# Two layer norms applied by ScalarE, and a sign in one operation, in a fused adaLN block

## The chip, the cores and the metric

The kernel runs on one core of a Trainium2 chip. The metric is the device time of one execution in microseconds; the time before is the median of three runs. The core has five engines with queues of their own that meet only at semaphores: TensorE (matrix products and transposes), VectorE, ScalarE, GpSimd and SyncE, which here only starts DMAs.

## The reference, cut to what matters

The reference is one transformer block on 16 sequences of 256 tokens with 128 features, with a modulation per sequence made from a condition vector:

```
h   = layernorm(x) * (1 + ca) + sa                 # first norm
q   = silu(h @ wq);  k = sigmoid(h @ wk);  v = h @ wv;  f = 1 - k
s   = sign(f - 0.5);  theta = pi * cumsum(s)       # cos(theta) flips by the sign
out = gla_scan(q*cos, k*cos, v, log f) * sigmoid(h @ wg1 @ wg2)
out = layernorm(out) * norm_w                      # second norm
x   = x + ga * (out @ wo)
h   = layernorm(x) * (1 + cb) + sb                 # third norm
x   = x + gb * moe(h)                              # 8 experts, top 2, relu
```

A layer norm is (x - mean) / sqrt(var + 1e-5) over the 128 features of a token. The scan decays its state by f at each step, with the sign of f - 0.5 as a rotation by pi: the signed decay is -f, and f where f is exactly 0.5.

## The kernel before

The 4096 tokens are worked in eight groups of 512 (four token tiles of 128). A round g runs three stages for three groups at once: the front of group g+1 (first norm, projections, decays), the attention of group g and the experts of group g-1. The rounds are written as one round ahead (g = -1), a first round with attention (g = 0), a hardware loop of three passes with two rounds in each pass, and two rounds that drain the pipeline. Every engine has a program of its own with the same loop.

The order of work within a round is written out by hand: `ORDER` for the loop, `FIRST_ORDER` and `LAST_ORDER` for the ends. It is a list of steps such as ("mix", 0), ("spread", 5), ("norm2", 0). Every engine walks the list and issues its own part of each step, so an engine's queue follows the list, and semaphores do the rest. A wait blocks whatever stands behind it in the same queue.

The scan is done in log steps. `level 1` to `level 7` multiply products of decays into q and k (L667, L676) and make 128x128 blocks of scores; `cross` and `mix` multiply them with v into pC. `og` (L687) takes the result out of PSUM times the gate. Then come the statistics (L543, L549) on VectorE, and `inverse_deviation` (L321) on GpSimd: it adds eps to the variance and raises it to -0.5 (`rstd`, L326, all four tiles in one 128x4 operation). `normalized` (L552) on VectorE subtracts the mean and multiplies by rstd, one operation per token tile. It makes `xn` (first norm), `on` (second, step "norm2") and `x2n` (third, step "norm3"). TensorE transposes each result (L765). ScalarE copies the transposed `on` to `onT` (L441), or applies the modulation to the transposed `xn` and `x2n` (L384).

The expert stage multiplies in split precision: ScalarE rounds `weighted` to `w_hid_hi` (L466), and the rests `w_hid_lo` are made half on GpSimd (L362) and half on VectorE (L719, steps "rest"); TensorE's products "down" need all of them. `weigh` (L714) multiplies the hidden layer with the scores that the product `spread` lays out. `res` (L724) is the last operation of VectorE's round.

The decay's sign is two operations of VectorE, L640 (`sgn` = 2 where f is 0.5, else 0) and L642 ((sgn - 1) * f).

Of the kernel before, what the change touches and what calls it, by code (L numbers as in the profile page):

```python
# [5 lines left out]
ALU = mybir.AluOpType  # L6
ACT = mybir.ActivationFunctionType
# [5 lines left out]
P = 128  # L13
# [43 lines left out]
def adaln_block_kernel(nc, x, wq, wk, wv, wo, wg1, wg2, norm_w, Wg, W1, b1, W2, b2, c, wmod, out):  # L57
# [12 lines left out]

    B, T, D = x.shape
    E, _, H = W1.shape
    GROUP = 512
    NG = B * T // GROUP
    NB = GROUP // T
    NT = GROUP // P
# [9 lines left out]
    with ExitStack() as ctx:  # L86
        def sb(name, shape, dt=F32):
            return ctx.enter_context(nc.sbuf_tensor(name, shape, dt))
# [4 lines left out]
        def sems(name, n):  # L93
            return [sem(f"{name}{i}") for i in range(n)]
# [13 lines left out]
        minus_half = sb("minus_half", [P, NT])  # L108
        eps4 = sb("eps4", [P, NT])
        first_wins = sb("first_wins", [P, NT * E])  # L110
        w_in = sb("w_in", [D, 4, D])
# [31 lines left out]
        mean_var = sb("mean_var", [P, 3, NT, 2])  # L143
        var_eps, rstd = sb("var_eps", [P, 3, NT]), sb("rstd", [P, 3, NT])
        xn, on, x2n, og = (sb(n, [P, NT, D]) for n in ("xn", "on", "x2n", "og"))
        hT, onT = sb("hT", [D, GROUP]), sb("onT", [D, GROUP])
        hT_hi, hT_lo = sb("hT_hi", [D, GROUP], F32R), sb("hT_lo", [D, GROUP], F32R)
        q_sig, qraw, f, sgn = (sb(n, [D, GROUP]) for n in ("q_sig", "qraw", "f", "sgn"))
        qk = sb("qk", [D, 2, GROUP])
# [31 lines left out]

        stats_done, aggr_done, eps_added, rstd_ready = (
            sems(n, 3) for n in ("stats_done", "aggr_done", "eps_added", "rstd_ready"))
        (xn_ready, xn_ps, hT_ready, hT_hi_ready, hT_lo_ready, q_ps, k_ps, f_ready, q_sig_ready, q_ready, sgn_ready, a_ready,
         og_ready, on_ready, on_ps, onT_ready, out_ps, x2_ready, x2n_ready, x2n_ps, h2T_ready, h2_hi_ready,
         h2_lo_ready, logit_ps, lead_ready, s12_ready, score_sum, score_hi_ready, score_ready,
         score_ps, sT_ready, cross_ps, cross_copied, mix_ps, wog_ready, sum_taken, back_ps, res_ready) = map(sem, (
            "xn_ready", "xn_ps", "hT_ready", "hT_hi_ready", "hT_lo_ready", "q_ps", "k_ps", "f_ready", "q_sig_ready", "q_ready", "sgn_ready",
            "a_ready", "og_ready", "on_ready", "on_ps", "onT_ready", "out_ps", "x2_ready", "x2n_ready", "x2n_ps",
# [35 lines left out]
        def start_ahead(eng, by_group, by_expert=()):  # L225
            for s in by_group:
                eng.sem_inc(s, 1)
            for s in by_expert:
                eng.sem_inc(s, E)
# [64 lines left out]
        def _(pool):  # L294
            pool.memset(ident[:], 0.0)
            pool.memset(ones[:], 1.0)
            pool.memset(minus_half[:], -0.5)
            pool.memset(eps4[:], EPS)
            pool.memset(b2_in[:], 0.0)
            pool.memset(score_parts[:].bitcast(F32), 0.0)  # L300
# [20 lines left out]
            def inverse_deviation(i, now):  # L321

                pool.wait_ge(aggr_done[i], now)
                pool.tensor_tensor(var_eps[:, i], mean_var[:, i, :, 1], eps4[:], ALU.add).then_inc(eps_added[i], 1)  # L324
                pool.wait_ge(eps_added[i], now)
                pool.tensor_tensor(rstd[:, i], var_eps[:, i], minus_half[:], ALU.pow).then_inc(rstd_ready[i], 1)  # L326

            def one_round(g, par, front, attention, experts):
# [35 lines left out]
                if isinstance(g, int) and g == 0:  # L364
                    pool.wait_ge(setup_act, ACT_SETUP[f"gates{B // 4 - 1}"])

            start_ahead(pool, [eps_added[0], eps_added[1], eps_added[2], *rstd_ready, hT_lo_ready, wog_ready],
                        [rest_ready[0]])
# [3 lines left out]
        def _(act):  # L372
            act.dma_start(wmod_sb[:], wmod.rearrange("k (j d) -> k j d", d=D)).then_inc(cond_loaded, 16)
            start_ahead(act, [hT_ready, hT_hi_ready, f_ready, q_sig_ready, *vg_copied, level_copied[6], level_copied[7], cross_copied,
                              onT_ready, h2T_ready, h2_hi_ready, s12_ready, sT_ready, sum_taken],
                        [*hid_ready, rounded])
# [3 lines left out]
            def modulated(out_tile, ps, which, g):  # L380

                for b in range(NB):
                    s = slice(b * T, (b + 1) * T)
                    last = act.activation(out_tile[:, s], ps[:, s], ACT.Identity,  # L384
                                          scale=modT[:, 2 * which + 1, bass.ds(g * NB + b, 1)],
                                          bias=modT[:, 2 * which, bass.ds(g * NB + b, 1)])
                return last

            def one_round(g, par, front, attention, experts):
                ahead, now, before, older = done(g + 1), done(g), done(g - 1), done(g - 2)  # L390
                for step, i in steps(front, attention, experts):
# [43 lines left out]
                    elif step == "cross":  # L435
                        act.wait_ge(cross_ps, now)
                        act.activation(ct[:], pB[:, 0:NB * P].rearrange("p (b t) -> p b t", b=NB),
                                       ACT.Copy).then_inc(cross_copied, 1)
                    elif step == "norm2":
                        act.wait_ge(on_ps, now)  # L440
                        act.activation(onT[:], pD[:], ACT.Copy).then_inc(onT_ready, 1)  # L441
                    elif step == "norm3":
                        act.wait_ge(x2n_ps, now)
                        wait_expert(act, up_ps[HH - 1], E - 1, older)
# [42 lines left out]
        def _(dve):  # L487
            start_ahead(dve, [*stats_done, *aggr_done, xn_ready, q_ready, sgn_ready, a_ready, og_ready, on_ready,
                              x2_ready, x2n_ready, h2_lo_ready, lead_ready, score_sum, score_hi_ready, score_ready,
                              *level_copied[:6], *carried.values(), *route_step.values(), res_ready],  # L490
# [60 lines left out]

            def normalized(i, out_tile, src, now):  # L552
                dve.wait_ge(rstd_ready[i], now)
                for t in range(NT):
                    last = dve.tensor_scalar(out_tile[:, t], src[:, t], mean_var[:, i, t, 0:1],  # L555
                                             rstd[:, i, t:t + 1], ALU.subtract, ALU.mult)
                return last
# [63 lines left out]
            def one_round(g, par, front, attention, experts):  # L621
                ahead, now, before, older = done(g + 1), done(g), done(g - 1), done(g - 2)
                first = isinstance(g, int) and g == 0
                for step, i in steps(front, attention, experts):
# [3 lines left out]
                    elif step == "norm1":  # L628
                        normalized(0, xn, x_sb[:, 1 - par], ahead).then_inc(xn_ready, 1)
                        if isinstance(g, int) and g == -1:  # L630
# [6 lines left out]
                    elif step == "decays":  # L637

                        dve.wait_ge(f_ready, ahead)
                        dve.tensor_scalar(sgn[:], f[:], 0.5, 2.0, ALU.is_equal, ALU.mult).then_inc(sgn_ready, 1)  # L640
                        dve.wait_ge(sgn_ready, ahead)
                        dve.scalar_tensor_tensor(decay[0][:], sgn[:], 1.0, f[:], ALU.subtract, ALU.mult).then_inc(a_ready, 1)  # L642
                        dve.wait_ge(q_ready, ahead)
# [41 lines left out]
                    elif step == "mix":  # L685
# [4 lines left out]
                        statistics(1, og, now)  # L690
                    elif step == "norm2":
                        normalized(1, on, og, now).then_inc(on_ready, 1)
                    elif step == "out":
# [5 lines left out]
                        statistics(2, x2[:, par], now)  # L699
                    elif step == "norm3":  # L700
                        normalized(2, x2n, x2[:, par], now).then_inc(x2n_ready, 1)
                    elif step == "h2_lo":
# [248 lines left out]
```

## Time and profile before

| | |
|---|---|
| time, median of 3 runs | 455.11 us (454.3 to 455.4) |
| span of the profiled execution | 450.7 us, 6444 instructions |
| time less span | 4.4 us |
| TensorE busy | 377.6 us (84%) |
| VectorE busy | 357.6 us (79%), 832 operations |
| ScalarE busy | 229.2 us (51%), 386 operations |
| GpSimd busy | 153.9 us (34%), 152 operations |
| chain that ended last | TensorE 39%, VectorE 37%, issue 11%, GpSimd 7%, ScalarE 4% |
| mean granted clock of TensorE | 0.920 |

The profiled execution is shown by its span, from the first to the last instruction; its own time is not measured apart, and the runs' median lies 4.4 us above the span. A busy share is an average over the span. The chain follows the work that ended last back from the end, at each step to what released it; "issue" is time in which an engine waited for nothing that the profile shows, and a "q" behind an engine's name is its sequencer. In the rows PE is TensorE, PEld its weight load, DVE is VectorE, ACT ScalarE, POOL GpSimd and SP SyncE; out<-in are the program's tiles.

### The profile page before, as it was taken

How to read it: one execution, taken by the hardware profiler on the slowest of the kernel's cores; microseconds unless marked ns; L12 is line 12 of the kernel's file. 1: busy time of each engine (PE TensorE's matmuls, PEld its weight loads, DVE VectorE, ACT ScalarE, POOL GpSimd, SP SyncE). 2: the span in 40 equal slices, each digit the busy share in tenths (PEclk: the TensorE clock that was granted, in tenths of full speed). 3: DMA queues.
4: the chain of work that ended last, by engine and by line, in shares of the span. 5: the costliest groups of instructions: out<-in, count | busy, mean ns of one | idle time of the engine just before them, and what ended most of it. 6: DMA issues, size and time to landing. Idle time of an engine off the chain costs nothing.

```text
span 450.7 us, 6444 instructions
## 1 busy us (share of the span) xinstructions
PE 377.6 (84%) x1961; PEld 307.3 (68%) x1961; DVE 357.6 (79%) x832; ACT 229.2 (51%) x386; POOL 153.9 (34%) x152
## 2 busy tenths in 40 slices
PE   4647779997999885997999886998999889977894
PEld 3536669776777664776777675876787678755672
DVE  3583366989999894889999894988999899797583
ACT  1521234575556553475556453475556556444672
POOL 2450250454035321354035331353125432233252
PEclk9975666999999897999999897998999899989999
DMA  7200000000000001000100001000010000000000
GB/s 212 94 0 1 0 24 2 0 2 0 24 24 2 1 1 49 0 0 0 31 16 0 1 0 49 0 0 0 12 35 0 0 1 23 1 0 1 25 1 23
DMA packets 11451, 7.40 MB, mean 16 GB/s; under 512 B 744, under 2 KB 10784, under 8 KB 11424
## 3 DMA queue, kind: packets, MB, share of 16 engines
q1 hardware_dynamic: 11280, 6.72, 5.0%
q10 hardware_dynamic: 144, 0.39, 0.2%
q8 instruction: 8, 0.13, 0.1%
q14 instruction: 19, 0.16, 0.1%
HBM read 5.01 MB, written 2.10 MB: 16 GB/s over the span
## 4 chain that ended last, share of the span: by engine, by line
PE 39%; DVE 37%; issue 11%; POOL 7%; ACT 4%; DVEq 1%; POOLq 0%; ACTq 0%
PE sum_ps L734 8%; PE pC L734 8%; PE hid_ps L734 6%; DVE x2n L555 5%; PE pA L734 5%; POOL w_hid_lo L362 5%; DVE qk L667 4%; DVE w_hid_lo L719 3%; DVE weighted L714 3%; PE pB L734 3%; PE pD L734 2%; DVE stat L543 2%; PE spread_ps L734 2%; DVE decay L562 2%; POOL rstd L326 2%
## 5 line engine op out<-in xcount | busy, mean ns | idle before, releaser
L362 POOL TENSOR_TENSOR w_hid_lo<-weighted,w_hid_hi 128x512 fp32r<-128x512 f32 x64 | 91.0, 1430 | 148.0 <-ACT w_hid_hi L466 147.8
L461 ACT ACTIVATE hid<-hid_ps,b1T 128x512 f32<-128x512 f32 x128 | 83.1, 682 | 38.0 <-DVE weighted L714 25.4
L466 ACT ACTIVATE w_hid_hi<-weighted 128x1024 fp32r<-128x1024 f32 x64 | 67.1, 1060 | 46.3 <-DVE weighted L714 31.3
L714 DVE TENSOR_TENSOR weighted<-hid,spread_ps 128x1024 f32<-128x1024 f32 x64 | 77.6, 1212 | 11.1 <-PE spread_ps L734 7.4
L719 DVE TENSOR_TENSOR w_hid_lo<-weighted,w_hid_hi 128x512 fp32r<-128x512 f32 x64 | 61.9, 994 | 2.4 <-ACT w_hid_hi L466 2.3
L734 PE MATMUL sum_ps<-w_hid_hi,w_hi 128*128 128x512 f32 x128 | 53.8, 421 | 5.7 <-DVE w_hid_lo L719 2.9
L734 PE MATMUL hid_ps<-h_hi,w_hi 128*128 128x512 f32 x128 | 56.2, 439 | 0.9 <-ACT hid L461 0.8
L734 PE MATMUL hid_ps<-h_hi,w_lo 128*128 128x512 f32 x128 | 51.8, 405 | 0.0
L734 PE MATMUL hid_ps<-h_lo,w_hi 128*128 128x512 f32 x128 | 51.7, 404 | 0.0
L734 PE MATMUL sum_ps<-w_hid_hi,w_lo 128*128 128x512 f32 x128 | 51.1, 399 | 0.0
L734 PE MATMUL sum_ps<-w_hid_lo,w_hi 128*128 128x512 f32 x128 | 51.1, 399 | 0.0
L667 DVE TENSOR_TENSOR qk<-qk,decay 128x512 f32<-128x512 f32 x48 | 36.2, 754 | 11.2 <-PE pC L734 6.5
L324 POOL TENSOR_TENSOR var_eps<-mean_var,eps 128x4 f32<-128x4 f32 x24 | 4.8, 199 | 90.3 <-DVE mean_var L549 90.0
L734 PEld LDWEIGHTS sum_ps<-w_hid_hi,w_hi 128*128 128x128 f32 x128 | 24.6, 192 | 15.8 <-POOL w_hid_lo L362 8.1
L734 PE MATMUL spread_ps<-sT,pick 72*128 72x512 f32 x64 | 27.8, 434 | 4.2 <-DVE weighted L714 3.5
L734 PEld LDWEIGHTS hid_ps<-h_hi,w_hi 128*128 128x128 f32 x128 | 25.1, 196 | 5.8 <-ACT hid L461 2.4
L734 PEld LDWEIGHTS hid_ps<-h_hi,w_lo 128*128 128x128 f32 x128 | 24.9, 194 | 6.1
L734 PEld LDWEIGHTS sum_ps<-w_hid_hi,w_lo 128*128 128x128 f32 x128 | 24.3, 190 | 5.7
L326 POOL TENSOR_TENSOR rstd<-var_eps,minus_half 128x4 f32<-128x4 f32 x24 | 27.2, 1133 | 1.9
L734 PEld LDWEIGHTS hid_ps<-h_lo,w_hi 128*128 128x128 f32 x128 | 25.1, 196 | 3.8
L734 PEld LDWEIGHTS sum_ps<-w_hid_lo,w_hi 128*128 128x128 f32 x128 | 24.6, 192 | 4.3
L734 PE MATMUL pD<-qk 128*96 128x64 f32 (+1 forms) x128 | 17.3, 284 | 10.4 <-DVE qk L667 10.4
(179 smaller groups left out, 712.3 us busy)
## 6 DMA issues: line engine op xcount, KB each, us to landing
x_sb<-in_L_attn_x_dram SPq DMA_DIRECT2D x8, 256.0 KB, 3.0
out_dram<-res SPq DMA_DIRECT2D x8, 256.0 KB, 2.3
w_sb<-in_L_ffn_W_dram SPq DMA_DIRECT2D x1, 1024.0 KB, 6.8
wmod_sb<-in_L_wmod_dram ACTq DMA_DIRECT2D x1, 384.0 KB, 3.3
wg_sb<-in_L_attn_wg_dram SPq DMA_DIRECT2D x2, 64.0 KB, 3.4
w_in<-in_L_attn_wq_dram SPq DMA_DIRECT2D x1, 64.0 KB, 2.6
w_in<-in_L_attn_wk_dram SPq DMA_DIRECT2D x1, 64.0 KB, 2.2
w_in<-in_L_attn_wv_dram SPq DMA_DIRECT2D x1, 64.0 KB, 2.3
```

The lines of the kernel that those rows point to most:

```text
L324: pool.tensor_tensor(var_eps[:, i], mean_var[:, i, :, 1], eps4[:], ALU.add).then_inc(eps_added[i], 1)
L326: pool.tensor_tensor(rstd[:, i], var_eps[:, i], minus_half[:], ALU.pow).then_inc(rstd_ready[i], 1)
L362: pool.tensor_tensor(w_hid_lo[:, i % 2, 0], weighted[:, i % 2, 0], w_hid_hi[:, i % 2, 0].bitcast(F32), ALU.subtract).then_inc(rest_ready[0 ...
L461: act.activation(hid[:, i % 2, j], hid_ps[j][:], ACT.Relu, bias=b1T[:, i * HH + j:i * HH + j + 1]).then_inc(hid_ready[j], 1)
L466: act.activation(w_hid_hi[:, i % 2], weighted[:, i % 2], ACT.Copy).then_inc(rounded, 1)
L543: last = dve.bn_stats(stat[:, i, t], src[:, t])
L555: last = dve.tensor_scalar(out_tile[:, t], src[:, t], mean_var[:, i, t, 0:1], rstd[:, i, t:t + 1], ALU.subtract, ALU.mult)
L562: return dve.tensor_tensor(decay[m + 1][:], pair[:, :, 0], pair[:, :, 1], ALU.mult)
L667: dve.tensor_tensor(part_view, part_view, over.unsqueeze(3).to_broadcast([D, 2, blocks, m]), ALU.mult).then_inc(carried[i + 1], 1)
L714: dve.tensor_tensor(weighted[:, i % 2], hid[:, i % 2], spread_ps[:].unsqueeze(1).to_broadcast([P, HH, GROUP]), ALU.mult).then_inc(weighted ...
L719: dve.tensor_tensor(w_hid_lo[:, i % 2, 1], weighted[:, i % 2, 1], w_hid_hi[:, i % 2, 1].bitcast(F32), ALU.subtract).then_inc(rest_ready[1], 1)
L734: return pe.matmul(o, lhsT, rhs, start=start, stop=stop)
```

## The change

ScalarE applies the second and third norm: for each token tile it computes rstd * x + shift with shift = -mean * rstd, as one activation with a scale and a bias per token. GpSimd makes the shift: it takes the negated mean beside the variance, and multiplies by rstd behind it. The first norm stays on VectorE, with the same GpSimd steps except the last. In the queue of ScalarE the new operations stand at the steps "norm2" and "norm3", ahead of the wait for the transposes that were there. The decay becomes one operation, (f == 0.5) - f. The semaphores on_ready and x2n_ready are now raised by ScalarE, sgn_ready goes and shift_ready comes.

```diff
@@ GpSimd
             pool.memset(eps4[:], EPS)
+            pool.memset(zero4[:], 0.0)
...
                 pool.wait_ge(aggr_done[i], now)
-                pool.tensor_tensor(var_eps[:, i], mean_var[:, i, :, 1], eps4[:], ALU.add).then_inc(eps_added[i], 1)
+                pool.tensor_tensor(var_eps[:, i], mean_var[:, i, :, 1], eps4[:], ALU.add)
+                pool.tensor_tensor(minus_mean[:, i], zero4[:], mean_var[:, i, :, 0], ALU.subtract).then_inc(eps_added[i], 1)
                 pool.wait_ge(eps_added[i], now)
                 pool.tensor_tensor(rstd[:, i], var_eps[:, i], minus_half[:], ALU.pow).then_inc(rstd_ready[i], 1)
+                if i > 0:
+                    pool.wait_ge(rstd_ready[i], now)
+                    pool.tensor_tensor(shift[:, i], minus_mean[:, i], rstd[:, i], ALU.mult).then_inc(shift_ready[i], 1)
@@ ScalarE
+            def normalized(i, out_tile, src, now):
+
+                act.wait_ge(shift_ready[i], now)
+                for t in range(NT):
+                    last = act.activation(out_tile[:, t], src[:, t], ACT.Identity,
+                                          scale=rstd[:, i, t:t + 1], bias=shift[:, i, t:t + 1])
+                return last
...
                     elif step == "norm2":
+                        normalized(1, on, og, now).then_inc(on_ready, 1)
                         act.wait_ge(on_ps, now)
...
                     elif step == "norm3":
+                        normalized(2, x2n, x2[:, par], now).then_inc(x2n_ready, 1)
                         act.wait_ge(x2n_ps, now)
@@ VectorE
-            start_ahead(dve, [*stats_done, *aggr_done, xn_ready, q_ready, sgn_ready, a_ready, og_ready, on_ready,
-                              x2_ready, x2n_ready, h2_lo_ready, lead_ready, score_sum, score_hi_ready, score_ready,
+            start_ahead(dve, [*stats_done, *aggr_done, xn_ready, q_ready, a_ready, og_ready,
+                              x2_ready, h2_lo_ready, lead_ready, score_sum, score_hi_ready, score_ready,
...
                         dve.wait_ge(f_ready, ahead)
-                        dve.tensor_scalar(sgn[:], f[:], 0.5, 2.0, ALU.is_equal, ALU.mult).then_inc(sgn_ready, 1)
-                        dve.wait_ge(sgn_ready, ahead)
-                        dve.scalar_tensor_tensor(decay[0][:], sgn[:], 1.0, f[:], ALU.subtract, ALU.mult).then_inc(a_ready, 1)
+                        dve.scalar_tensor_tensor(decay[0][:], f[:], 0.5, f[:], ALU.is_equal, ALU.subtract).then_inc(a_ready, 1)
...
-                    elif step == "norm2":
-                        normalized(1, on, og, now).then_inc(on_ready, 1)
...
-                    elif step == "norm3":
-                        normalized(2, x2n, x2[:, par], now).then_inc(x2n_ready, 1)
```

## Rows read from the trace of the kernel before

**Rows 1.** The page, busy time of each engine, its share and its instructions.
```profile
PE 377.6 (84%) x1961; PEld 307.3 (68%) x1961; DVE 357.6 (79%) x832; ACT 229.2 (51%) x386; POOL 153.9 (34%) x152
```
**Rows 2.** The chain of waits at the first jump: start us, us, what.
```profile
168.49 0.06 DVEq L235
168.55 2.77 issue
...
171.38 3.01 issue
```
**Rows 3.** Timeline of VectorE at two borders of groups: start us, us, engine, line.
```profile
120.92 0.68 DVE L724 TENSOR_TENSOR res<-spread_ps,x 128x512 f32<-128x512 f32 x1
...
143.60 0.69 DVE L687 SCALAR_TENSOR_TENSOR og<-pC,gate 128x512 f32<-128x512 f32 x1 [0.96 <-PE pC L734]
...
168.41 0.68 DVE L724 TENSOR_TENSOR res<-spread_ps,x 128x512 f32<-128x512 f32 x1
...
198.64 0.69 DVE L687 SCALAR_TENSOR_TENSOR og<-pC,gate 128x512 f32<-128x512 f32 x1 [0.96 <-PE pC L734]
```
**Rows 4.** DMA queues, 168.6 to 269.7 us (one pass): packets, MB, share.
```profile
q14 instruction: 5, 0.04, 0.1%
```
**Rows 5.** DMA queues, 168.6 to 176 us, then 219 to 221 us.
```profile
q14 instruction: 3, 0.02, 0.9%
...
q14 instruction: 1, 0.01, 1.7%
```
**Rows 6.** Timeline of ScalarE behind the first jump.
```profile
167.99 1.38 ACT L461 ACTIVATE hid<-hid_ps,b1T 128x512 f32<-128x512 f32 x2 [0.82 <-PE hid_ps L734]
```
**Rows 7.** DMA queues, 67 to 168.5 us (the first pass).
```profile
q8 instruction: 5, 0.08, 0.3%
```
**Rows 8.** Timeline of each engine at the second norm of one group.
```profile
145.69 0.20 POOL L324 TENSOR_TENSOR var_eps<-mean_var,eps 128x4 f32<-128x4 f32 x1 [0.22 <-DVE mean_var L549]
145.97 1.01 POOL L326 TENSOR_TENSOR rstd<-var_eps,minus_half 128x4 f32<-128x4 f32 x1
...
145.81 2.01 ACT L466 ACTIVATE w_hid_hi<-weighted 128x1024 fp32r<-128x1024 f32 x2
...
147.01 3.04 DVE L555 TENSOR_SCALAR on<-og,mean_var,rstd 128x128 f32<-128x128 f32 x4 [0.29 <-POOL rstd L326]
...
150.11 1.11 PE L765 MATMUL pD<-ident,on 128*128 128x128 f32 x4 [1.90 <-DVE on L555]
```
**Rows 9.** Timeline of VectorE and ScalarE at the third norm of two groups.
```profile
159.29 2.52 DVE L555 TENSOR_SCALAR x2n<-x,mean_var,rstd 128x128 f32<-128x128 f32 x4
...
159.54 0.40 ACT L424 ACTIVATE v<-pA 128x256 f32<-128x256 f32 x1
162.70 1.02 ACT L384 ACTIVATE h2T<-pB,modT 128x256 f32<-128x256 f32 x2 [2.77 <-PE pB L765]
...
259.49 3.50 DVE L555 TENSOR_SCALAR x2n<-x,mean_var,rstd 128x128 f32<-128x128 f32 x4
...
260.95 0.40 ACT L424 ACTIVATE v<-pA 128x256 f32<-128x256 f32 x1
```
**Rows 10.** Groups by shape: busy us, mean ns | idle before, releaser.
```profile
L384 ACT ACTIVATE h2T<-pB,modT 128x256 f32<-128x256 f32 x16 | 8.2, 561 | 22.7 <-PE pB L765 22.7
...
L441 ACT ACTIVATE onT<-pD 128x512 f32<-128x512 f32 x8 | 4.8, 597 | 23.6 <-PE pD L765 23.6
...
L461 ACT ACTIVATE hid<-hid_ps,b1T 128x512 f32<-128x512 f32 x128 | 83.1, 682 | 38.0 <-DVE weighted L714 25.4 <-PE hid_ps L734 12.1
...
L555 DVE TENSOR_SCALAR xn<-x_sb,mean_var,rstd 128x128 f32<-128x128 f32 x32 | 8.8, 336 | 1.4 <-POOL rstd L326 1.4
```
**Rows 11.** Timeline of TensorE behind the second norm of two groups.
```profile
154.48 0.40 PE L734 MATMUL spread_ps<-sT,pick 72*128 72x512 f32 x1
...
205.15 0.66 PE L765 MATMUL pD<-ident,on 128*128 128x128 f32 x4 [1.91 <-DVE on L555]
...
208.18 0.39 PE L734 MATMUL spread_ps<-sT,pick 72*128 72x512 f32 x1
```

More of the change, by code:

```diff
@@ L109, in adaln_block_kernel @@
         eps4 = sb("eps4", [P, NT])
+        zero4 = sb("zero4", [P, NT])
         first_wins = sb("first_wins", [P, NT * E])
@@ L143, in adaln_block_kernel @@
         mean_var = sb("mean_var", [P, 3, NT, 2])
-        var_eps, rstd = sb("var_eps", [P, 3, NT]), sb("rstd", [P, 3, NT])
+        var_eps, rstd, minus_mean, shift = (sb(n, [P, 3, NT]) for n in ("var_eps", "rstd", "minus_mean", "shift"))
         xn, on, x2n, og = (sb(n, [P, NT, D]) for n in ("xn", "on", "x2n", "og"))
@@ L147, in adaln_block_kernel @@
         hT_hi, hT_lo = sb("hT_hi", [D, GROUP], F32R), sb("hT_lo", [D, GROUP], F32R)
-        q_sig, qraw, f, sgn = (sb(n, [D, GROUP]) for n in ("q_sig", "qraw", "f", "sgn"))
+        q_sig, qraw, f = (sb(n, [D, GROUP]) for n in ("q_sig", "qraw", "f"))
         qk = sb("qk", [D, 2, GROUP])
@@ L180, in adaln_block_kernel @@
             ["cond", "wg1", "mod", "wg12", "gate_rows"] + [f"gates{i}" for i in range(B // 4)])}
-        stats_done, aggr_done, eps_added, rstd_ready = (
-            sems(n, 3) for n in ("stats_done", "aggr_done", "eps_added", "rstd_ready"))
-        (xn_ready, xn_ps, hT_ready, hT_hi_ready, hT_lo_ready, q_ps, k_ps, f_ready, q_sig_ready, q_ready, sgn_ready, a_ready,
+        stats_done, aggr_done, eps_added, rstd_ready, shift_ready = (
+            sems(n, 3) for n in ("stats_done", "aggr_done", "eps_added", "rstd_ready", "shift_ready"))
+        (xn_ready, xn_ps, hT_ready, hT_hi_ready, hT_lo_ready, q_ps, k_ps, f_ready, q_sig_ready, q_ready, a_ready,
          og_ready, on_ready, on_ps, onT_ready, out_ps, x2_ready, x2n_ready, x2n_ps, h2T_ready, h2_hi_ready,
@@ L187, in adaln_block_kernel @@
          score_ps, sT_ready, cross_ps, cross_copied, mix_ps, wog_ready, sum_taken, back_ps, res_ready) = map(sem, (
-            "xn_ready", "xn_ps", "hT_ready", "hT_hi_ready", "hT_lo_ready", "q_ps", "k_ps", "f_ready", "q_sig_ready", "q_ready", "sgn_ready",
+            "xn_ready", "xn_ps", "hT_ready", "hT_hi_ready", "hT_lo_ready", "q_ps", "k_ps", "f_ready", "q_sig_ready", "q_ready",
             "a_ready", "og_ready", "on_ready", "on_ps", "onT_ready", "out_ps", "x2_ready", "x2n_ready", "x2n_ps",
@@ L365, in one_round @@
                     pool.wait_ge(setup_act, ACT_SETUP[f"gates{B // 4 - 1}"])
-            start_ahead(pool, [eps_added[0], eps_added[1], eps_added[2], *rstd_ready, hT_lo_ready, wog_ready],
+            start_ahead(pool, [eps_added[0], eps_added[1], eps_added[2], *rstd_ready, *shift_ready[1:], hT_lo_ready, wog_ready],
                         [rest_ready[0]])
@@ L374, in _ @@
             start_ahead(act, [hT_ready, hT_hi_ready, f_ready, q_sig_ready, *vg_copied, level_copied[6], level_copied[7], cross_copied,
-                              onT_ready, h2T_ready, h2_hi_ready, s12_ready, sT_ready, sum_taken],
+                              onT_ready, on_ready, x2n_ready, h2T_ready, h2_hi_ready, s12_ready, sT_ready, sum_taken],
                         [*hid_ready, rounded])
@@ L550, in statistics, with normalized @@
                 last.then_inc(aggr_done[i], 1)
-            def normalized(i, out_tile, src, now):
-                dve.wait_ge(rstd_ready[i], now)
+            def normalized(out_tile, src, now):
+                dve.wait_ge(rstd_ready[0], now)
                 for t in range(NT):
-                    last = dve.tensor_scalar(out_tile[:, t], src[:, t], mean_var[:, i, t, 0:1],
-                                             rstd[:, i, t:t + 1], ALU.subtract, ALU.mult)
+                    last = dve.tensor_scalar(out_tile[:, t], src[:, t], mean_var[:, 0, t, 0:1],
+                                             rstd[:, 0, t:t + 1], ALU.subtract, ALU.mult)
                 return last
@@ L628, in one_round @@
                     elif step == "norm1":
-                        normalized(0, xn, x_sb[:, 1 - par], ahead).then_inc(xn_ready, 1)
+                        normalized(xn, x_sb[:, 1 - par], ahead).then_inc(xn_ready, 1)
                         if isinstance(g, int) and g == -1:
```

## The prediction, made before the changed kernel was run

> **What bounds the kernel now.** I read the page first. TensorE is busy for 84% of the span, VectorE for 79%, ScalarE for 51%, GpSimd for 34% [rows 1]; none is full, so the time is a chain of hand-overs. The chain of waits came next. In steady state a group takes some 47 us, and VectorE and TensorE pass the chain back and forth. Two things in it concern the change. At the end of a loop pass (two groups) the chain has nothing but VectorE's sequencer: the branch at 168.49, then 2.77 and 3.01 us of "issue" [rows 2]. And at the second and third norm it runs through "on" and "x2n" on VectorE.
>
> The timeline prices the jump. From "res" (last operation of a group) to "og" of the next it takes 143.60 - 120.92 = 22.68 us inside a pass, and 198.64 - 168.41 = 30.23 us over the jump [rows 3]. The difference, 7.55 us, holds the two stalls and TensorE's slow restart behind them. Three passes make two jumps: 15.1 us.
>
> **What the jump waits for.** A pass brings five packets on the queue that carries these engines' code, 0.04 MB in all, so 8 KB each [rows 4]. Three of them come right behind the jump and one at 219 to 221 us, in the middle of the pass [rows 5]. In the program a pass has 285 instructions on VectorE (operations, waits, counters, the branch). A single one, the loop's first, runs between the two stalls [rows 2], so the second stall must be for another packet. About 128 instructions later comes the packet at 219 to 221. I read a packet as 128 instructions, then, and place the loop: 1 instruction in a first block, 128, 128, and 28 in a fourth, where entering each block fetches the next. With the one fetched ahead that is five blocks, and at the jump the first two are gone. ScalarE has about 165 instructions in a pass in the program, in two blocks and one ahead; behind the same jump it shows no gap but 0.82 us for a product of TensorE [rows 6]. So at least three blocks stay, and not five. TensorE's own queue brings five packets in the first pass [rows 7] and none in the later ones, so its store keeps far more than the neighbours of the running block. I take four for VectorE.
>
> **The change, part by part.**
>
> *VectorE's instructions.* In the loop "on" and "x2n" (four operations each) and the sign (one) go, in two groups: 18 of 285, and 267 remain (their waits ride on operations). Ahead of the loop go three start counts (on_ready, x2n_ready, sgn_ready), one sign in the first round and nine operations in the second: 13. So the loop begins with 14 instructions in its first block instead of 1, fills the second, and ends with the 125th of the third (14 + 128 + 125 = 267). With the one ahead that makes four blocks, where there were five. If four are kept, the jump finds its target, both stalls go, and the jump costs what an inner boundary costs: -15.1 us. The other bound is nothing. In between, the first stall stays and the second hides behind the 14 instructions: -3.01 us at each jump. I take -15.1. What is late next is what the inner boundary shows: VectorE, TensorE and ScalarE busy in the same order.
>
> [...]
>
> *Norm 2 moves to ScalarE.* In the group of rows 8 rstd ends at 145.97 + 1.01 = 146.98. "on" then takes 3.04 us on VectorE, to 150.05, beside GpSimd's w_hid_lo. ScalarE finishes its second w_hid_hi at 145.81 + 2.01 = 147.82 and idles until the transposes. The new operations stand exactly there. Their nearest form is L384, 128x256 with pointer scale and bias: 561 ns [rows 10], and 1.02 us for a pair [rows 9], so starts 0.46 apart. Half the columns take off 0.10 (597 ns for 512 in "onT", 0.40 for 256 in "v" [rows 9, 10]): starts 0.36 apart, 0.46 for the last, 3 x 0.36 + 0.46 = 1.54 us. Bounds: 4 x 0.30 = 1.2 us as plain copies ("v" less 0.10), and 4 x 0.68 = 2.73 us by the 682 ns of L461 [rows 10]. So "on" ends at 147.82 + 1.54 = 149.36 instead of 150.05: -0.69.
>
> *GpSimd's additions.* minus_mean before rstd and shift behind it cost like var_eps, 0.20 us each [rows 8], the shift 0.08 more for its wait. The shift is there at about 147.5, still ahead of ScalarE's 147.82: nothing. GpSimd's next w_hid_lo starts 0.5 us later; TensorE reaches the product that needs it only after "spread" at 154.48 [rows 11]. Without that cover it costs 0.5 us per norm.
>
> *Norm 3 moves.* ScalarE ends its last "v" at 159.54 + 0.40 = 159.94, VectorE "x2n" at 159.29 + 2.52 = 161.81 [rows 9]. Queued behind "v" the four end at 159.94 + 1.54 = 161.48: -0.33, on top of the -0.69 that everything ahead gained. Two groups later "v" ends at 261.35 and "x2n" at 262.99 [rows 9]: 262.89, -0.10. So 1.02 in three groups and 0.79 in four (I count the last attention round among these): 3.1 + 3.2 = 6.2 us. Round 0, with other neighbours, I set to nothing, between -1 and +0.6.
>
> *What waits behind.* On ScalarE relu 7 stood behind the transposes of "on" before and still does; "final" likewise at norm 3. On VectorE rest 4, rest 5 and weigh 6 come forward and now meet GpSimd's w_hid_lo; TensorE wants weigh 6 about 2 us after it is ready. h2_lo will wait for ScalarE instead of VectorE.
>
> *The sign.* One operation and one hand-over go on VectorE, which now gets there early: nothing on the path.
>
> [...]
>
> **Sum.** -15.1 - 6.2 = -21.3 us. The span is 450.7 us and the median of the runs 455.1, so 4.4 us lie around the span and stay: 455.1 - 21.3 = 433.8.
>
> **TensorE's clock.** The wait before the transposes of "on" is 1.9 us in every group, but in five of seven the granted clock then falls to 1.2 GHz. From the transposes to "spread" it takes 154.48 - 150.11 = 4.37 us where it fell and 208.18 - 205.15 = 3.03 us where it stayed [rows 8, 11]: 1.34 us per fall. The wait shrinks to 1.2 us. I count nothing; bounds -6.7 (no fall) and +2.7 us (two more).
>
> **The rivals.**
> 1. [...] Time: 455.1 - 6.2 = 448.9, chance 0.18. With the second stall hidden behind the 14 instructions: 448.9 - 6.0 = 442.9, chance 0.12.
> 2. *ScalarE becomes the late one and the kernel slower.* At 0.68 us per tile and no overlap "on" ends at 147.82 + 2.73 = 150.55, 0.5 later than now, and "x2n" another 0.9 to 1.1: 1.5 per group, 7 x 1.5 = 10.5 us, 465.6 with the jump as it is. It decides from 0.56 us per tile, where norm 2 gains nothing. Against: 561 ns belong to twice the columns, and pairs overlap. Chance 0.05.
> 3. *The norms' gain is given back* to TensorE's order (down 6 waits for GpSimd's later w_hid_lo, before the transposes of "x2n") and the jump stays: 454 to 456. Chance 0.05.
>
> **How the numbers follow.** Forecast 0.60; by itself 427 to 438 (clock bounds and tile price). The range for 8 in 10 takes in the jump that stays, with some spread of its own: 427 to 451. A measurement of this kernel cannot tell 0.3% (1.4 us) from no change. Faster: 0.60 + 0.30, less 0.02 for small losses that add up, 0.88; same 0.06; slower 0.06.
>
> **What would show it.** Right: no 2.8 us stretch behind the branch, "res" to "og" near 22.7 us at every boundary, two code packets per pass or fewer; "on" and "x2n" on ScalarE at about 1.5 us for four, ending 0.7 and 0.8 to 1.0 us earlier counted from "og"; VectorE's busy time down by some 45 us (about 6 per group [rows 8, 9]), with little effect of its own. Wrong: a stall behind the branch (then 443 or 449), tiles of 0.56 us or more, "h_lo" later than now.

## The result: 423.8 us, and the profile after

The changed kernel takes 423.81 us (median of 4 runs, 422.88 to 424.92); the kernel before takes 454.71 us beside it (4 runs, 454.12 to 455.4). The ratio is 0.9335, interval 0.9299 to 0.937: 30.9 us less, where 21.3 were forecast.

The page of the changed kernel: busy time, then the clock that TensorE was granted in 40 slices, in tenths of full speed.

```profile
PE 361.7 (85%) x1961; PEld 293.6 (69%) x1961; DVE 328.5 (78%) x760; ACT 252.7 (60%) x450; POOL 170.9 (40%) x193
...
PEclk9975656999999999999999999999999999999999
```

VectorE has 29.1 us less than in [rows 1], ScalarE 23.5 more. From the eighth slice on the clock is at 9 in every slice; its mean rose from 0.920 to 0.950. The traces give the clock as a share of full speed. Products of 512 columns start 0.43 us apart where it is 0.50 (`before`, 178.79 to 180.50 us) and 0.23 us apart where it is 1.00 (170.22 to 170.92 us). At 0.50 that is 1.2 columns per ns; the 1.2 and 2.4 GHz of the prediction and the expectations are an estimate from it, with one column taken for a tick.

The jump first. The timeline of VectorE at the two borders of [rows 3]:

```profile
119.65 0.68 DVE L734 TENSOR_TENSOR res<-spread_ps,x 128x512 f32<-128x512 f32 x1
...
142.61 0.69 DVE L701 SCALAR_TENSOR_TENSOR og<-pC,gate 128x512 f32<-128x512 f32 x1 [0.96 <-PE pC L744]
...
164.95 0.68 DVE L734 TENSOR_TENSOR res<-spread_ps,x 128x512 f32<-128x512 f32 x1
165.55 0.69 DVE L668 TENSOR_TENSOR at<-pB,ident 128x512 f32<-128x512 f32 x1
...
188.13 0.69 DVE L701 SCALAR_TENSOR_TENSOR og<-pC,gate 128x512 f32<-128x512 f32 x1 [0.96 <-PE pC L744]
```

Inside a pass 142.61 - 119.65 = 22.96 us, over the jump 188.13 - 164.95 = 23.18, where it was 30.23. The loop's first operation, `at`, follows `res` at once. The DMA queues of the second and third pass (165 to 347 us) have no row for the queue q14 of [rows 4] any more:

```profile
## 3 DMA queue, kind: packets, MB, share of 16 engines
q1 hardware_dynamic: 4224, 2.10, 4.1%
```

The second norm of the group of [rows 8], on all engines:

```profile
144.81 2.03 ACT L482 ACTIVATE w_hid_hi<-weighted 128x1024 fp32r<-128x1024 f32 x2
...
145.14 1.01 POOL L329 TENSOR_TENSOR rstd<-var_eps,minus_half 128x4 f32<-128x4 f32 x1
...
146.23 0.41 POOL L332 TENSOR_TENSOR shift<-minus_mean,rstd 128x4 f32<-128x4 f32 x1
...
146.75 1.63 ACT L399 ACTIVATE on<-og,shift,rstd 128x128 f32<-128x128 f32 x4
...
148.43 0.66 PE L775 MATMUL pD<-ident,on 128*128 128x128 f32 x4 [1.23 <-ACT on L399]
...
151.47 0.40 PE L744 MATMUL spread_ps<-sT,pick 72*128 72x512 f32 x1
```

The third norm of that group, on ScalarE:

```profile
156.52 0.40 ACT L438 ACTIVATE v<-pA 128x256 f32<-128x256 f32 x1
156.78 1.66 ACT L399 ACTIVATE x2n<-x,shift,rstd 128x128 f32<-128x128 f32 x4
```

`x2n` follows `v` at once, as forecast. `on` takes 1.63 us on ScalarE and starts when its second w_hid_hi ends. TensorE waits 1.23 us instead of 1.90, its four transposes take 0.66 us instead of 1.11, and from them to `spread` it takes 3.04 us instead of 4.37 [rows 11]: here the clock did not fall (1.00 from 148.43 to 151.90 us).

The profiled execution of before was shorter than the median, so the kernel before was profiled once more (told below), and that profile is compared here. The time from `og` to the end of `on`, from there to `x2`, and from `x2` to the end of `x2n`, each summed over the seven groups behind the first (us, then busy time by engine). The kernel before, profiled again:

```profile
sum 45.25, PE 32.27 PEld 23.70 DVE 42.65 ACT 25.90 POOL 33.68; mean PE 4.61 PEld 3.39 DVE 6.09 ACT 3.70 POOL 4.81
...
sum 24.11, PE 23.04 PEld 20.09 DVE 16.35 ACT 18.13 POOL 0.00; mean PE 3.29 PEld 2.87 DVE 2.34 ACT 2.59 POOL 0.00
...
sum 56.56, PE 49.74 PEld 37.74 DVE 53.29 ACT 25.01 POOL 33.90; mean PE 7.11 PEld 5.39 DVE 7.61 ACT 3.57 POOL 4.84
```

The changed kernel:

```profile
sum 40.34, PE 32.15 PEld 23.67 DVE 36.74 ACT 36.40 POOL 32.34; mean PE 4.59 PEld 3.38 DVE 5.25 ACT 5.20 POOL 4.62
...
sum 18.41, PE 17.36 PEld 14.18 DVE 8.28 ACT 13.10 POOL 8.38; mean PE 2.48 PEld 2.03 DVE 1.18 ACT 1.87 POOL 1.20
...
sum 50.45, PE 43.98 PEld 33.90 DVE 45.92 ACT 40.01 POOL 34.69; mean PE 6.28 PEld 4.84 DVE 6.56 ACT 5.71 POOL 4.96
```

The stage in the middle is the telling one. No instruction on its path was changed, and it lost 5.70 us. With the two jumps (30.30 + 30.26 = 60.56 us from `res` to `og` there, 23.18 + 23.16 = 46.34 here) the differences are -14.2, -4.9, -5.7 and -6.1, in all -30.9; the spans, 453.5 and 423.2, differ by 30.3. The other 0.6 us are small losses elsewhere.

### The profile page after: what moved, and what is told of

Read it like the earlier page. It is cut to its first block, busy times and chain, and to the rows that moved or that the text cites. A ratio compares the mean times of both kernels' runs of the same rounds, so it can differ in the third digit from the quotient of the medians.

```text
span 423.2 us, 6478 instructions
## 1 busy us (share of the span) xinstructions
PE 361.7 (85%) x1961; PEld 293.6 (69%) x1961; DVE 328.5 (78%) x760; ACT 252.7 (60%) x450; POOL 170.9 (40%) x193
## 4 chain that ended last, share of the span: by engine, by line
PE 43%; DVE 28%; ACT 14%; issue 11%; POOL 2%; DVEq 1%; POOLq 0%; ACTq 0%
PE sum_ps L744 10%; PE pC L744 8%; PE hid_ps L744 7%; DVE weighted L724 6%; DVE qk L681 6%; PE pA L744 4%; PE pB L744 3%; ACT w_hid_hi L482 3%; ACT on L399 3%; ACT x2n L399 3%; DVE stat L559 2%; PE pD L744 2%; PE spread_ps L744 2%; DVE at L698 2%; DVE w_hid_lo L729 2%
## 5 line engine op out<-in xcount | busy, mean ns | idle before, releaser
L368 POOL TENSOR_TENSOR w_hid_lo<-weighted,w_hid_hi 128x512 fp32r<-128x512 f32 x64 | 94.4, 1485 | 118.1 <-ACT w_hid_hi L482 118.1
L729 DVE TENSOR_TENSOR w_hid_lo<-weighted,w_hid_hi 128x512 fp32r<-128x512 f32 x64 | 70.0, 1112 | 7.4 <-ACT w_hid_hi L482 6.9
L744 PE MATMUL hid_ps<-h_hi,w_hi 128*128 128x512 f32 x128 | 55.0, 430 | 0.8 <-ACT hid L477 0.7
L744 PE MATMUL hid_ps<-h_lo,w_hi 128*128 128x512 f32 x128 | 50.6, 395 | 0.0
L681 DVE TENSOR_TENSOR qk<-qk,decay 128x512 f32<-128x512 f32 x48 | 41.1, 855 | 11.6 <-PE pC L744 6.1
L355 POOL TENSOR_TENSOR hT_lo<-hT,hT_hi 128x512 fp32r<-128x512 f32 x8 | 10.3, 1291 | 45.6 <-ACT hT_hi L418 45.6
L329 POOL TENSOR_TENSOR rstd<-var_eps,minus_half 128x4 f32<-128x4 f32 x24 | 26.1, 1089 | 1.9
```

The lines of the kernel that those rows point to most:

```text
L355: pool.tensor_tensor(hT_lo[:], hT[:], hT_hi[:].bitcast(F32), ALU.subtract).then_inc(hT_lo_ready, 1)
L368: pool.tensor_tensor(w_hid_lo[:, i % 2, 0], weighted[:, i % 2, 0], w_hid_hi[:, i % 2, 0].bitcast(F32), ALU.subtract).then_inc(rest_ready[0 ...
L681: dve.tensor_tensor(part_view, part_view, over.unsqueeze(3).to_broadcast([D, 2, blocks, m]), ALU.mult).then_inc(carried[i + 1], 1)
L729: dve.tensor_tensor(w_hid_lo[:, i % 2, 1], weighted[:, i % 2, 1], w_hid_hi[:, i % 2, 1].bitcast(F32), ALU.subtract).then_inc(rest_ready[1], 1)
L744: return pe.matmul(o, lhsT, rhs, start=start, stop=stop)
```

## The experiments

Each kernel ran beside the kernel before, in three sessions (four experiments in each) on three chips; its medians there were 453.95, 454.61 and 454.86 us. Between kernels of different sessions up to about 1 us can be the session's.

### Is it the place of VectorE's loop?

```diff
+                for _ in range(8):
+                    dve.sem_inc(spare, 1)
                 dve.wait_ge(setup_act, ACT_SETUP["w_in_hi"])
```

The kernel before, with this edit:

> The kernel before, with eight counter increments more on VectorE ahead of its loop, in the 2.7 us that it waits for the rounded weights in the setup; nothing else changes, so the loop keeps its 285 instructions and only begins eight places later: 121, 128 and 36 instructions in three blocks of 128 instead of 1, 128, 128 and 28 in four. Theory 'place in the code store': the stalls at both jumps go, and the time falls by 2 x 7.05 = 14.1 us, from 454.7 to about 440.6 (438 to 442.5), with res to og at some 23 us over the jump and no code packets behind the branch. Rival 'fewer instructions or less VectorE work': the place does not matter, the time stays at 454.5 to 455.5.

Measured: 438.56 us (437.56 to 440.24), ratio 0.968 [0.964, 0.972]. The timeline of VectorE at the first jump:

```profile
168.64 0.68 DVE L727 TENSOR_TENSOR res<-spread_ps,x 128x512 f32<-128x512 f32 x1
169.28 0.69 DVE L657 TENSOR_TENSOR at<-pB,ident 128x512 f32<-128x512 f32 x1
...
191.78 0.69 DVE L690 SCALAR_TENSOR_TENSOR og<-pC,gate 128x512 f32<-128x512 f32 x1 [0.96 <-PE pC L737]
```

23.14 us over the jump, no code packet in the pass. Eight instructions more, none of them in the loop, made the kernel 15.4 us faster. So the stall goes without one instruction or operation less on VectorE; only the place of the loop was changed.

The changed kernel with the same eight increments, and with sixteen:

> The changed kernel with the same eight increments ahead of VectorE's loop: its 267 instructions then lie 6, 128, 128 and 5 in four blocks, where they lay 14, 128 and 125 in three. Theory 'place in the code store': the stalls come back at both jumps, with code packets in every pass; 6 instructions run ahead of the second stall. 423.8 + 12 to 15 = 436 to 439 us. Rival 'fewer instructions': 267 stay short of what the store holds, 423.5 to 425 us.

> The changed kernel with sixteen increments: 126, 128 and 13 in three blocks. Theory 'place in the code store': no stall again, 423 to 425 us, although there are more instructions ahead of the loop than with eight. Rival 'more instructions ahead are what costs': 438 us or more.

Measured: 432.83 us (430.05 to 434.09), 0.953 [0.947, 0.958], and 423.01 us (422.1 to 423.44), 0.932 [0.928, 0.936]. Eight bring the stall back, sixteen take it away. With eight, the chain at the first jump, then the code queue of that pass:

```profile
163.59 0.06 DVEq L237
163.65 3.56 issue
```

```profile
q14 instruction: 5, 0.04, 0.1%
```

Five packets again, but one long stall per jump (3.56 us, 3.25 at the second jump) and not two, so it cost 9.8 us and not 12 to 15. That is the split that rival 1 had: the instructions ahead of the second stall hide most of it. Ahead of VectorE's fourth operation behind the jump 0.88 us of "issue" are left (0.73 at the second jump), where the kernel with sixteen has none.

One increment alone in the kernel before:

> The kernel before with one counter increment more on VectorE ahead of its loop: the loop's first instruction, which was the last of a block of 128, becomes the first of the next, and the 285 lie 128, 128 and 29 in three blocks. Theory 'place in the code store', with the block borders counted right: 438 to 440 us, as with eight increments. Rival 'the count of the borders is off by one or more': the stalls stay, 454 to 455.5 us.

Measured: 439.74 us (438.99 to 441.14), 0.968 [0.964, 0.973]. One instruction is worth 15.1 us, and the borders were counted to the instruction. The queue q14 moves 19 packets in the whole execution of each of the three profiles whose loop lies in four blocks, and 9 in each of the eleven whose loop lies in three. One increment on VectorE took ten packets off it, so it carries VectorE's code; whether it carries ScalarE's, no run shows.

The 128 can be estimated from the runs too, if a stall means a fourth block of B instructions. Before, the loop's first instruction is the last of its block: one increment ended the stall. In the changed kernel the loop begins 13 instructions earlier, with 14 in its first block, and its 267 did not stall, so 14 + 2B is at least 267. With eight increments there were 6 and it stalled, so 6 + 2B is below 267. B lies between 127 and 130. The five packets of the pass of [rows 4] agree (`before`, stretches of 0.25 us): three start in 169.50 to 169.75, 172.50 to 172.75 and 175.00 to 175.25 us, behind the branch; one in 219.50 to 219.75, when VectorE was at the loop's 125th instruction, with the 130th, the first of the third block, at 220.50; one in 258.25 to 258.50, during the 249th, where the fourth block begins with the 258th. The last two run 5 and 9 instructions ahead of their border; that entering a block fetches the one behind it is a reading of this. How many blocks the store keeps, and which, no run shows by itself; that it keeps four, one of them fetched ahead, remains a reading that fits all fourteen profiles.

The queue q8 moves 8 packets in the kernel before, five of them in the first pass [rows 7] and none from 164 to 392 us; with the transposes added on TensorE alone (the filled first round, below) it moves 9, so it carries TensorE's code. What its store keeps no run shows beyond that.

### How far is a profile's span from the runs' median?

The kernel before, unchanged:

> The kernel before, unchanged, for its own span beside its own time. The profiled execution of before had a span of 450.7 us, while its runs take 454.1 to 455.4; of the changed kernel time and span of one execution lie 1.7 us apart. Theory 'the profiled execution was a quick one': the span is 452.4 to 453.7 here, 1.7 us below the time, and TensorE's clock falls at the second norm in more groups than five of seven, or stays low longer. Rival 'more time lies around the span of this kernel': span 450.7, time 455.

Measured: 455.19 us at a span of 453.5, so 1.7 us lie around the span, as in the changed kernel (424.92 and 423.2). The runs of before in the three sessions show the same 1.7 us; their spans go from 450.5 (mean clock 0.920) to 454.0 (0.905). The execution that the prediction was read from had one of the shortest. The granted clock between the end of `on` and `x2` in two groups, in that execution and then in this one (window, its length, busy times and counts, clock, DMA):

```profile
103.83:106.52 2.69, 2.63 (x17) 2.12 (x18) 2.34 (x5) 1.94 (x4) 0.00 (x0) 1.00 0.00 0
...
205.10:207.78 2.68, 2.63 (x17) 2.12 (x18) 2.33 (x3) 1.93 (x4) 0.00 (x0) 1.00 0.00 0
```

```profile
103.85:107.46 3.61, 3.55 (x16) 3.08 (x17) 2.34 (x5) 2.73 (x5) 0.00 (x0) 0.67 0.00 0
...
206.55:210.16 3.61, 3.55 (x16) 3.11 (x17) 2.34 (x5) 2.73 (x5) 0.00 (x0) 0.63 0.00 0
```

Two groups that had kept 1.00 fell here, to 0.67 and 0.63; five of seven groups fell in that execution, all seven in this one. The wait ahead of them is as long in both executions (1.90 to 1.91 us, and 1.90 to 1.92); which groups fall differs from one to the next.

### Which part of the change feeds the clock?

Four kernels start from the kernel before with VectorE's loop in three blocks (438.56 and 439.74 us above, in other sessions). The second norm alone on ScalarE; the third alone; the sign alone. The cut shows the first; GpSimd's new steps come along in it and in the second, with the shift of that norm only:

```diff
@@ VectorE, step norm2
-                        normalized(1, on, og, now).then_inc(on_ready, 1)
@@ ScalarE, step norm2
+                        normalized(1, on, og, now).then_inc(on_ready, 1)
```

> Only the second norm on ScalarE, third norm and sign as before; VectorE's loop (277 instructions) begins so that it lies in three blocks, as in the kernel before with eight increments (438.56 us), against which this stands. Theory 'clock': norm 2 gives 7 x 0.70 = 4.9 us of its own, and since TensorE's wait before the transposes of on falls from 1.9 to 1.2 us, its clock stays at 2.4 GHz in every group; four to seven falls of 1.34 us give 5.4 to 9.4 us more: 424.5 to 428.5 us, mean granted clock 0.95. Rival 'norm 2 only by its own length': 433 to 434.5 us, clock 0.93 as there.

> Only the third norm on ScalarE, second norm and sign as before, VectorE's loop again in three blocks; against 438.56 us. Theory 'clock sits at norm 2': the falls stay, and norm 3 gives 0.1 to 0.5 us per group, 1 to 4 us in all: 434.5 to 437.5 us, mean clock 0.93. Rival 'the gain beyond the prediction came from norm 3': 429 to 432 us.

> Only the sign in one operation, VectorE's loop (283 instructions) in three blocks; against 438.56 us. Theory: off the path, 437.8 to 439.3 us. Rival 'one operation of 0.41 us and one hand-over less in each of eight groups': 435 us.

Measured: 427.86 us (427.14 to 430.34), 0.942 [0.939, 0.944]; 438.9 us (436.83 to 440.73), 0.967 [0.962, 0.972]; 438.13 us (437.72 to 439.36), 0.965 [0.962, 0.968]. The second norm is worth 10.7 us, of which its own length explains 4.9. In its profiled execution, the slowest of five, the clock fell all the same in the last of the seven groups, behind a wait of 1.20 us (`on` to `x2`, as above):

```profile
378.45:381.96 3.51, 2.77 (x13) 2.54 (x14) 1.20 (x3) 1.75 (x3) 1.20 (x1) 0.68 0.00 0
```

The six others kept 1.00, behind waits of 1.19 to 1.23 us. So falls were rarer behind the shorter wait, one in seven groups against five and seven in seven, and not ruled out. The sign is worth nothing. The third norm alone misses its expectation. The first and the third stage, summed as above, of the kernel with one increment and then of this one:

```profile
sum 45.23, PE 32.26 PEld 23.70 DVE 42.62 ACT 25.96 POOL 33.62; mean PE 4.61 PEld 3.39 DVE 6.09 ACT 3.71 POOL 4.80
...
sum 56.13, PE 49.20 PEld 37.31 DVE 53.20 ACT 25.08 POOL 33.60; mean PE 7.03 PEld 5.33 DVE 7.60 ACT 3.58 POOL 4.80
```

```profile
sum 46.26, PE 32.19 PEld 23.68 DVE 42.59 ACT 25.93 POOL 34.64; mean PE 4.60 PEld 3.38 DVE 6.08 ACT 3.71 POOL 4.95
...
sum 54.10, PE 48.01 PEld 36.77 DVE 46.22 ACT 35.63 POOL 36.51; mean PE 6.86 PEld 5.25 DVE 6.60 ACT 5.09 POOL 5.22
```

The third norm's stage gains 2.0 us, but GpSimd's `minus_mean` stands ahead of rstd at the second norm too, where VectorE now waits 0.15 us longer per group: 1.0 us back. What is left, 1.0, these medians cannot tell from nothing.

The fourth kernel leaves both norms on VectorE and gives TensorE something to do in its wait; the transposed identity is overwritten by the transposes of `on`:

```diff
+                        pe.wait_ge(level_copied[6], now)
+                        for t in range(NT):
+                            pe.transpose(pD[:, t * P:(t + 1) * P], ident[:], ident[:])
                         pe.wait_ge(on_ready, now)
-                        pe.wait_ge(level_copied[6], now)
```

> Both norms and the sign as before, VectorE's loop in three blocks (eight increments); in addition TensorE transposes the identity four times into the same PSUM tile just ahead of its wait for on, where its result is overwritten. on comes no earlier than before. Theory 'clock': TensorE's idle time there falls from 1.9 to about 1.2 us, the clock stays at 2.4 GHz, and 438.56 falls by 5 to 8 us to 430.5 to 433.5 us, mean clock 0.95. Rival 'the length of the norm alone': 438 to 440 us.

Measured: 431.55 us (430.24 to 432.57), 0.949 [0.946, 0.952]; 7.0 and 8.2 us below its two bases. TensorE at the second norm, then the three stages as above:

```profile
148.72 0.60 PE L856 MATMUL pD<-ident 128*128 128x128 f32 x4
150.80 0.66 PE L768 MATMUL pD<-ident,on 128*128 128x128 f32 x4 [1.47 <-DVE on L558]
```

```profile
sum 45.24, PE 35.37 PEld 27.24 DVE 42.66 ACT 25.91 POOL 33.62; mean PE 5.05 PEld 3.89 DVE 6.09 ACT 3.70 POOL 4.80
...
sum 18.44, PE 17.36 PEld 14.16 DVE 16.34 ACT 13.09 POOL 0.00; mean PE 2.48 PEld 2.02 DVE 2.33 ACT 1.87 POOL 0.00
...
sum 53.33, PE 44.93 PEld 34.52 DVE 52.78 ACT 29.34 POOL 32.53; mean PE 6.42 PEld 4.93 DVE 7.54 ACT 4.19 POOL 4.65
```

`on` comes no earlier (45.24 and 45.25), and yet the second stage is as short as in the changed kernel, and the third loses 3.23 us. The granted clock is 1.00 in every group of all three stages. That is the clock alone: 24.11 - 18.44 + 56.56 - 53.33 = 8.9 us. What is left is the norms: 45.24 - 40.34 = 4.9 us for the second, 53.33 - 50.45 = 2.9 for the third.

The same from the other side, in the changed kernel:

```diff
+                        act.wait_ge(shift_ready[1], now)
+                        for t in range(2):
+                            act.activation(extra[:, t], og[:, t], ACT.Identity,
+                                           scale=rstd[:, 1, t:t + 1], bias=shift[:, 1, t:t + 1])
                         normalized(1, on, og, now).then_inc(on_ready, 1)
```

> The changed kernel with two extra tile operations on ScalarE ahead of the second norm (og into a tile that nothing reads), so on ends 0.72 us later, about where it ended before the change, and TensorE waits 1.9 us for it again. The jump stays cheap: VectorE's code is untouched. Theory 'clock': 7 x 0.72 = 5.0 us of its own, and the falls come back in four to seven groups at 1.34 us, 5.4 to 9.4 us more: 434 to 438.5 us, mean granted clock 0.91 to 0.93. Rival 'the clock stays high for another reason (less VectorE work, no stalls)': 428 to 429.5 us, clock 0.95.

Measured: 439.69 us (438.5 to 440.59), 0.967 [0.963, 0.971], mean clock 0.926. 15.9 us are lost for operations of 5 us, 1.2 more than the expectation allowed. TensorE at the second norm, and the sum of the second stage:

```profile
152.67 1.11 PE L780 MATMUL pD<-ident,on 128*128 128x128 f32 x4 [1.98 <-ACT on L400]
```

```profile
sum 24.10, PE 23.05 PEld 20.41 DVE 2.93 ACT 17.19 POOL 2.94; mean PE 3.29 PEld 2.92 DVE 0.42 ACT 2.46 POOL 0.42
```

The wait is 1.98 us again, the clock falls in six of the seven groups (from 248.49 to 251.08 us it stays at 1.00 behind the same wait), and the stage is back at 24.10. VectorE has its short queue and no stall here, so neither was what kept the clock up. Of the 15.6 us between the two spans the first stage holds 5.3, the second and third 8.5; the rest lies outside the three.

### A faster version

In the changed kernel's first attention round the clock is low for most of 26 to 74 us (mean 0.58). Two edits: transposes of the identity ahead of TensorE's waits in that round alone, and then, with 8 transposes instead of 20 ahead of level 2, GpSimd's two large operations cut in eight.

```diff
+                        if zero and i >= 2:
+                            keep_busy(spread_ps, 20 if i == 2 else 4)
                         pe.wait_ge(carried[i], now)
...
-                        pool.tensor_tensor(w1_lo[:], w1_sb[:], w1_hi[:].bitcast(F32), ALU.subtract)
+                        for e in range(E):
+                            last = pool.tensor_tensor(w1_lo[:, e], w1_sb[:, e], w1_hi[:, e].bitcast(F32), ALU.subtract)
```

> The changed kernel, with transposes of the identity on TensorE, whose results nothing reads, ahead of its waits in the first attention round: 20 before level 2, 4 before each of the levels 3 to 7 and the cross product, 8 before the transposes of on, 3 before the product out and 6 before the transposes of x2n. From about 26 to 74 us the changed kernel's clock is at 1.2 GHz nearly throughout, after an idle stretch of 5.14 us; a level's eight matmuls take 1.97 us there and 1.05 to 1.11 us ahead of it. Theory 'clock': it stays high, the six levels give 5 to 6 us, the rest of the round 2 to 4: 414 to 418 us, mean clock 0.99. Rival 'the fill delays the chain and wakes nothing': 424 to 428 us.

> As the kernel with the filled first round, but with 8 transposes instead of 20 before level 2, and GpSimd's two operations w1_lo and w2_lo (128x2048, 4.5 us each) each cut in eight. Beside the first of them VectorE's qk takes 5.05 us instead of 0.69, beside the second its decay takes 2.77 instead of 0.68. Theory 'VectorE waits for one whole operation of GpSimd': beside a piece of 0.57 us it waits at most that, which gives 3.5 us at the first and 1 to 1.5 at the second: 409 to 414 us. Rival 'both engines share a rate': VectorE's operations are slowed all the same, 414 to 418 us as with the fill alone.

Measured: 419.51 us (418.4 to 420.52), 0.924 [0.920, 0.929], and 417.62 us (416.4 to 417.98), 0.919 [0.914, 0.923]. That is 4.3 and 6.2 us below the changed kernel's 423.81 (1.0 and 1.5%), which ran in another session, and both miss their expectation; the second lies in the range of its rival. In the filled round the clock stays up 5 us longer and then falls all the same (windows as above, 4 us each; the changed kernel, then the filled one):

```profile
24.00:28.00 4.00, 0.27 (x1) 0.27 (x2) 4.00 (x3) 0.53 (x1) 3.13 (x1) 0.71 0.00 0
```

```profile
28.00:32.00 4.00, 2.62 (x17) 2.39 (x18) 3.27 (x15) 0.00 (x0) 1.55 (x3) 0.84 0.00 0
32.00:36.00 4.00, 4.00 (x20) 3.67 (x20) 1.43 (x4) 0.00 (x0) 0.17 (x1) 0.50 0.00 0
36.00:40.00 4.00, 4.00 (x24) 3.22 (x23) 1.57 (x5) 0.62 (x3) 0.00 (x0) 0.50 0.00 0
```

TensorE had waited 2.47 us ahead of level 3, for a `qk` of 2.82 us beside GpSimd's w1_lo. The rows of GpSimd and VectorE in the changed kernel, then both with the pieces:

```profile
22.62 4.51 POOL L350 TENSOR_TENSOR w_lo<-w_sb,w_hi 128x2048 fp32r<-128x2048 f32 x1 [3.20 <-ACT w_hi L494]
...
22.63 5.05 DVE L681 TENSOR_TENSOR qk<-qk,decay 128x512 f32<-128x512 f32 x1 [0.60 <-PE pC L744]
```

```profile
22.70 6.96 POOL L351 TENSOR_TENSOR w_lo<-w_sb,w_hi 128x256 fp32r<-128x256 f32 x8 [3.29 <-ACT w_hi L496]
...
22.62 0.69 DVE L683 TENSOR_TENSOR qk<-qk,decay 128x512 f32<-128x512 f32 x1 [0.60 <-PE pC L746]
23.23 0.82 DVE L580 TENSOR_TENSOR decay<-decay 128x128 f32<-128x128 f32 x1
...
24.84 1.04 DVE L683 TENSOR_TENSOR qk<-qk,decay 128x512 f32<-128x512 f32 x1
```

The `qk` that begins just behind the large operation ends 0.55 us behind its end (27.68 and 27.13 us), and so does the `qk` of the filled kernel that begins in the middle of it (28.47 and 27.92): in both, VectorE's operation did not end before the whole of GpSimd's had. Among the pieces the next `qk` takes 1.04 us. But more of VectorE's operations now meet a piece (three of `decay` take 0.82, 0.74 and 0.71 us, and 0.28, 0.21 and 0.18 in the filled kernel), the pieces take 6.96 us in all where the whole took 4.51, and the clock falls in this kernel too (0.66 from 28 to 32 us, 0.50 from 32 to 36). `og` of the first group comes 5.0 us earlier than in the changed kernel (41.94 and 46.98). `qk` takes 5.05 us beside GpSimd's operation of 4.51, and 0.69 in the filled kernel, ahead of that operation; by what the two engines hold each other up, no run shows.

## Why the prediction was wrong

**The step that failed** is "TensorE's clock. ... I count nothing". It is worth 8.9 us by the traces and 7 to 8 by the medians, and was the largest term after the jump. The rows for it were there: 1.34 us per fall [rows 8, 11], and a wait that would shrink. I priced the fall, gave no reason for setting it to nothing, and gave its absence no more than a bound. In the execution of the rows the clock between `on` and `x2` was 0.57, 0.67, 0.62, 0.68 and 0.91 in the five groups where it fell. Filling the wait kept it at 1.00 in all seven groups, and lengthening it again brought the falls back in six (0.56 to 0.93).

**The base was the second error.** "4.4 us lie around the span and stay" took the profiled execution for a median one. 1.7 us lie around it; the other 2.7 are two more falls of 1.34. From that execution's own time, about 450.7 + 1.7 = 452.4 (an execution of the same span in the third session took 452.47), the terms of the prediction with its own bound for the clock give 452.4 - 15.1 - 6.2 - 6.7 = 424.4 us. That is 0.6 above what was measured; the terms missing from the forecast were these two, and both are falls of the clock. That the sum comes so close is partly luck: the jump in it is 0.9 too large, the norms are 1.6 too small.

**The jump** was right: 15.1 forecast, 14.2 in the traces, 15.4 and 15.1 by the increments. Its reason, a loop in three blocks of 128 against four, held in the changed kernel and in the four kernels of the first experiment: a loop that lies in three blocks jumped back with no packet (none on q14 in the changed kernel from 165 to 347 us), and one in four with five per pass.

**Norm 2** was right: 0.69 forecast per group, 0.70 measured (4.9 in seven), with 1.63 us for the four tiles where 1.54 stood. GpSimd's shift took 0.41 us and not 0.28, and was still there ahead of ScalarE.

**Norm 3** was sized too small on top of it: 1.4 us forecast over seven groups (0.33 and 0.10), 2.9 measured. The last attention round gave 0.9 of that, where I had put 0.10: no `v` stands ahead of `x2n` there, and it starts when its shift is ready. The sign was hidden, as said, and GpSimd's additions at the second norm too, with about 0.1 us to spare between the shift's end and the start of `on`; no run takes them apart from the rest.

**The rivals.** The stall stayed in no run whose loop lies in three blocks. ScalarE did not become the late one: a tile took 0.41 us, and rival 2 needed 0.56. The norms' gain was not given back. But VectorE's operations that came forward to meet GpSimd grew, which is why its busy time fell by 29 us and not by some 45. Two of their groups in the changed kernel (busy us, mean ns; 61.9 us and 5.5 before, and the second takes 678 ns with the sign alone, where the norms have not moved):

```profile
L729 DVE TENSOR_TENSOR w_hid_lo<-weighted,w_hid_hi 128x512 fp32r<-128x512 f32 x64 | 70.0, 1112 | 7.4 <-ACT w_hid_hi L482 6.9
...
L656 DVE SCALAR_TENSOR_TENSOR decay<-f 128x512 f32<-128x512 f32 x8 | 14.1, 1764 | 0.0
```

**The range** ended at 427.0 because its lower bound was the sum with 6.7 us off, worked from the wrong base.

## What to carry to other kernels

Where an engine idles ahead of a stage and the granted clock falls in some groups and stays in others, shortening that wait can pay twice: the wait, and the slow stage behind it (here 4.9 us for the second norm, and 8.9 for the stages behind it when the clock stayed at 1.00). Price the fall from the two kinds of groups, count it as possible in every group, and read the base from the span of the execution that the rows come from. A shorter wait is no guarantee: the clock fell once behind 1.20 us. A stall behind a loop's branch can hang on one instruction ahead of the loop (15.1 us here): count the blocks that the loop touches, some 128 instructions each here, before changing the work in it.

## What was not expected of the hardware

One counter increment ahead of a loop took 15.1 us off a kernel of 454.9. Four transposes that compute nothing took 7 to 8 us off. In the first round TensorE is shown busy for the whole of 32 to 40 us with the fill and is granted 0.50 throughout; only from 40 to 44 us does the mean rise (0.88). Why the fill did not bring the clock back sooner is left open, as is what decides in which groups it falls behind a wait of 1.9 us.
